# Two multi-head attentions on Trainium2: the queries in one tile, score products over 32 partitions

## The edit

`head_qT` becomes one tile of 128 partitions without slots or zeros, written by one ScalarE instruction for each pair of sequences; VectorE's part and the fill are gone. Each score product reads only the 32 partitions of its quad, of the queries and of the keys.

```diff
--- before.py
+++ after.py
@@ -508,7 +508,7 @@
         sb = chip.sb
         self.chip = chip
 
-        self.qT = sb("head_qT", [128, QUADS, COLS])
+        self.qT = sb("head_qT", [128, COLS])
         self.largest = sb("head_largest", [128, 2, HEADS // 2])
         self.below = sb("head_below", [128, 2, HEADS // 2, KEYS])
         self.powers = sb("head_powers", [128, 2, HEADS // 2, SPAN])
@@ -517,19 +517,18 @@
         self.inverse = sb("head_inverse", [128, 2, HEADS])
         self.out = sb("head_out", [128, SEQS, DIM])
         self.outT = sb("head_outT", [128, COLS])
-        (self.filled, self.q_made, self.q_by_act, self.q_by_vector, self.scores_ready,
+        (self.filled, self.q_made, self.q_ready, self.scores_ready,
          self.largest_ready, self.below_ready, self.powers_ready, self.powers_turned,
          self.powersT_ready, self.heads_summed, self.sums_taken, self.inverse_ready,
          self.heads_out_ready, self.heads_turned, self.heads_outT_ready, self.projected) = (
             chip.sem(f"head_{t}") for t in (
-                "filled", "q_made", "q_by_act", "q_by_vector", "scores_ready", "largest_ready",
+                "filled", "q_made", "q_ready", "scores_ready", "largest_ready",
                 "below_ready", "powers_ready", "powers_turned", "powersT_ready", "heads_summed",
                 "sums_taken", "inverse_ready", "heads_out_ready", "heads_turned", "heads_outT_ready",
                 "projected"))
 
     def fill(self, pool):
         nc = self.chip.nc
-        nc.gpsimd.memset(self.qT[:, :, :], 0.0).then_inc(self.filled, 1)
         nc.gpsimd.memset(self.powers[:, :, :, KEYS:SPAN], 0.0).then_inc(self.filled, 1)
 
 
@@ -579,16 +578,16 @@
     def scores(self, pe, i):
         chip, buf = self.chip, self.buf
         j, half = divmod(i, 2)
-        pe.wait_ge(buf.q_by_act, nth(self.run, j // PAIR))
-        pe.wait_ge(buf.q_by_vector, nth(self.run, j // PAIR))
+        pe.wait_ge(buf.q_ready, nth(self.run, j // PAIR))
         pe.wait_ge(self.context.own_ready, j + 1)
         if i >= 2:
 
             pe.wait_ge(self.scores_taken, i - 1)
         for quad in (2 * half, 2 * half + 1):
+            rows = slice(32 * quad, 32 * quad + 32)
             last = chip.nc.tensor.matmul(chip.bank[:, self.SCORES + quad, 0:QUAD * KEYS],
-                                         buf.qT[:, quad, seq(j)],
-                                         self.context.own_kT[:, j, :, :]
+                                         buf.qT[rows, seq(j)],
+                                         self.context.own_kT[rows, j, :, :]
                                          .rearrange("p h k -> p (h k)"), start=True, stop=True)
         last.then_inc(buf.scores_ready, 1)
 
@@ -651,25 +650,11 @@
         last.then_inc(buf.projected, 1)
 
 
-    def take_q_by_act(self, act, g):
+    def take_q(self, act, g):
         chip, buf = self.chip, self.buf
         act.wait_ge(buf.q_made, nth(self.run, g))
-        for quad in range(QUADS // 2):
-            rows = slice(32 * quad, 32 * quad + 32)
-            last = chip.nc.scalar.activation(buf.qT[rows, quad, cols(g)],
-                                             chip.bank[rows, self.turn_bank(g), cols(0)],
-                                             ACT.Identity, bias=self.w["b_q"][rows, :])
-        last.then_inc(buf.q_by_act, 1)
-
-    def take_q_by_vector(self, dve, g):
-        chip, buf = self.chip, self.buf
-        dve.wait_ge(buf.q_made, nth(self.run, g))
-        for quad in range(QUADS // 2, QUADS):
-            rows = slice(32 * quad, 32 * quad + 32)
-            last = chip.nc.vector.tensor_scalar(buf.qT[rows, quad, cols(g)],
-                                                chip.bank[rows, self.turn_bank(g), cols(0)],
-                                                self.w["b_q"][rows, :], None, ALU.add)
-        last.then_inc(buf.q_by_vector, 1)
+        chip.nc.scalar.activation(buf.qT[:, cols(g)], chip.bank[:, self.turn_bank(g), cols(0)],
+                                  ACT.Identity, bias=self.w["b_q"]).then_inc(buf.q_ready, 1)
 
     def take_heads(self, act, g):
         chip, buf = self.chip, self.buf
@@ -721,7 +706,7 @@
             self.context.make_k(pe)
             self.project_q(pe, 0)
             self.context.make_v(pe, 0)
-        pe.wait_ge(buf.filled, 2)
+        pe.wait_ge(buf.filled, 1)
         if not self.follows:
             for i in range(2):
                 self.scores(pe, i)
@@ -747,8 +732,7 @@
                     self.project_q(pe, 1)
                 else:
 
-                    pe.wait_ge(buf.q_by_act, nth(self.run, PAIRS[-1]))
-                    pe.wait_ge(buf.q_by_vector, nth(self.run, PAIRS[-1]))
+                    pe.wait_ge(buf.q_ready, nth(self.run, PAIRS[-1]))
             self.aside.aside(pe, "tensor", i)
             sum_values(i, 1)
             if i == 0 and self.follows:
@@ -785,10 +769,9 @@
         if not self.follows:
             chip.take_turned(act, self.p, 0, self.turn_bank(0))
             self.context.take_k(act)
-            act.wait_ge(buf.filled, 1)
-            self.take_q_by_act(act, 0)
+            self.take_q(act, 0)
             chip.take_turned(act, self.p, 1, self.turn_bank(1))
-            self.take_q_by_act(act, 1)
+            self.take_q(act, 1)
         exps(0)
         for i in range(self.UNITS):
             take_powers(i, 0)
@@ -823,12 +806,9 @@
 
         if not self.follows:
             self.w.wait(dve)
-            dve.wait_ge(buf.filled, 1)
-            self.take_q_by_vector(dve, 0)
             chip.normalise(dve, self.p, 1)
             self.softmax(dve, 0)
             self.context.take_v(dve, 0)
-            self.take_q_by_vector(dve, 1)
             self.softmax(dve, 1)
             for c in range(1, self.CHUNKS):
                 self.context.take_v(dve, c)
@@ -839,9 +819,7 @@
         for i in range(1, self.UNITS):
             if i + 2 < self.UNITS:
                 self.softmax(dve, i + 2)
-            if i == 1 and self.follows:
-                self.take_q_by_vector(dve, 1)
-            elif i == 6:
+            if i == 6:
                 self.add(dve, 0)
             elif i == 7:
                 chip.normalise(dve, self.p + 1, 0)
@@ -998,7 +976,7 @@
             elif k == 27:
                 chip.take_turned(act, self.p + 1, 0, BESIDE)
             elif k == 29:
-                self.after.take_q_by_act(act, 0)
+                self.after.take_q(act, 0)
         self.after.aside.square(act)
         take_out(1)
         chip.load_table(self.next_table)
@@ -1048,8 +1026,6 @@
                 add(0)
             elif step == 11:
                 chip.normalise(dve, self.p + 1, 0)
-            elif step == 14:
-                self.after.take_q_by_vector(dve, 0)
         self.after.softmax(dve, 0)
         add(1)
 
```

## The program it belongs to

```python
xn = layernorm(x)                                  # 128 tokens x 128
q = xn @ Wq.T + bq                                 # 16 heads of 8
k, v = ctx @ Wk.T + bk, ctx @ Wv.T + bv            # 77 keys
for h in range(16):
    s = q[:, 8*h:8*h+8] @ k[:, 8*h:8*h+8].T / sqrt(8)      # 128 x 77 (clipped and masked in layer 2)
    out[:, 8*h:8*h+8] = softmax(s) @ v[:, 8*h:8*h+8]
x = x + out @ Wo.T + bo
```

## The kernel as it stood

| | us |
|---|---|
| median of 3 runs | 253.01 (252.62 to 255.64) |
| profiled execution, time of its own | none recorded |
| profiled execution, span of the slowest core | 250.5 |
| spans of the 8 cores | 245.9 to 250.5 |
| PE busy | 229.9 (92%) |
| DVE busy | 152.0 (61%) |
| ACT busy | 103.4 (41%) |
| POOL busy | 52.5 (21%) |

### Profiler output for the unedited kernel

How to read it: one execution, slowest core, us unless ns; L and a number is a source line. 1 busy time by engine, 2 the same in 40 slices (tenths; PEclk the granted TensorE clock), 3 DMA queues, 4 the chain that set the end, 5 groups by cost and what they waited for, 6 DMA issues and landing times.

```text
span 250.5 us, 3809 instructions; the slowest of 8 cores (245.9 to 250.5 us)
## 1 busy us (share of the span) xinstructions
PE 229.9 (92%) x1332; PEld 174.0 (69%) x1332; DVE 152.0 (61%) x473; ACT 103.4 (41%) x269; POOL 52.5 (21%) x85
## 2 busy tenths in 40 slices
PE   6689999999999799999999399989999998999995
PEld 4467898878878587989666222378787876478773
DVE  2477574577686788643249742256666667735582
ACT  2234445544346555652365000125665751341312
POOL 7470400110010343411116000022121212162020
PEclk9799999999999999995899755899999999999999
DMA  5999200000000000000000000000000000000001
GB/s 124 275 304 343 78 0 4 1 0 3 0 0 1 3 0 0 3 1 0 3 0 1 0 0 0 0 3 0 0 3 0 0 4 0 1 0 3 0 1 44
DMA packets 3836, 7.53 MB, mean 30 GB/s; under 512 B 1307, under 2 KB 2715, under 8 KB 3432
## 3 DMA queue, kind: packets, MB, share of 16 engines
q1 hardware_dynamic: 3816, 7.28, 9.6%
HBM read 7.01 MB, written 0.26 MB: 29 GB/s over the span
## 4 chain that ended last, share of the span: by engine, by line
PE 67%; DVE 16%; ACT 6%; issue 4%; DMA 3%; POOL 1%; SPq 1%; POOLq 0%; ACTq 0%; DVEq 0%
PE bank L712 8%; PE bank L589 7%; PE bank L930 5%; PE bank L1187 5%; PE bank L911 5%; PE bank L211 4%; PE bank L698 4%; DMA x_stream<-in_x 3%; PE bank L1861 3%; ACT slots_powers L1632 2%; PE bank L1162 2%; PE bank L1876 2%; PE bank L1177 2%; PE bank L449 2%; PE bank L1501 1%
## 5 line engine op out<-in xcount | busy, mean ns | idle before, releaser
L211 PE MATMUL bank<-idle 128*128 128x256 bf16 x292 | 39.2, 291 | 1.0 <-POOL minus_half L355 1.0
L211 PEld LDWEIGHTS bank<-idle 128*128 128x128 bf16 x292 | 30.2, 104 | 7.4 <-POOL minus_half L355 1.0
L240 POOL TENSOR_TENSOR ln_rstd<-ln_shifted_var,minus_half 128x2 f32<-128x2 f32 x16 | 11.2, 703 | 106.3 <-DVE ln_shifted_var L234 106.3
L712 PEld LDWEIGHTS bank<-x_v,head_powersT 128*128 128x128 f32 x192 | 25.2, 200 | 2.1 <-DVE x_v L463 0.6
L712 PE MATMUL bank<-x_v,head_powersT 128*128 128x36 f32 x192 | 25.8, 278 | 0.5 <-DVE x_v L463 0.4
L774 ACT COPY head_powersT<-bank 128x384 f32<-128x384 f32 x32 | 15.3, 481 | 22.7 <-PE bank L698 22.4
L589 PE MATMUL bank<-x_own_kT,head_qT 128*128 128x308 f32 x64 | 19.3, 426 | 1.4 <-POOL x_own_kT L434 0.9
L981 ACT ACTIVATE wide<-bank,w_tree_in 128x256 f32<-128x256 f32 (+1 forms) x32 | 13.5, 472 | 14.3 <-DVE tree_decide L1015 14.3
L698 PE MATMUL bank<-w_x,head_powers 128*128 128x128 f32 x96 | 16.4, 284 | 2.6 <-issue 1.8
L911 PE MATMUL bank<-xnT,w_tree_in 128*128 128x256 f32 (+1 forms) x64 | 17.2, 385 | 0.2
L283 DVE TENSOR_TENSOR x_stream<-bank,x_stream 128x256 f32<-128x256 f32 x14 | 5.9, 423 | 18.0 <-PE bank L650 9.2
(11 more groups left out here) (233 smaller groups left out, 428.8 us busy)
## 6 DMA issues: line engine op xcount, KB each, us to landing
w_moe<-in_moe SPq DMA_DIRECT2D x1, 1176.0 KB, 18.4
w_tree_in<-in_tree_in SPq DMA_DIRECT2D x1, 1029.0 KB, 11.3
w_tree_out<-in_tree_out SPq DMA_DIRECT2D x1, 1024.0 KB, 14.7
w_gated<-in_gated SPq DMA_DIRECT2D x1, 584.0 KB, 19.2
w_slots<-in_slots SPq DMA_DIRECT2D x1, 580.0 KB, 15.5
w_x<-in_x SPq DMA_DIRECT2D x1, 451.0 KB, 5.5
w_masks<-in_masks SPq DMA_DIRECT2D x1, 399.8 KB, 12.4
w_x<-in_x SPq DMA_DIRECT2D x1, 387.0 KB, 7.6
```

The source lines that it names most:

```text
L211: self.nc.tensor.matmul(self.bank[:, bank, cols(0)], self.idle[:, :], self.idle[:, 0:1].broadcast_to([128, PAIR * TOK]), start=True, stop= ...
L712: last = nc.tensor.matmul(bank[:, self.SUMS, self.WIDTH * part:self.WIDTH * (part + 1)], buf.powersT[:, part, c * TOK:(c + 1) * TOK], self ...
```

## Timing with the edit

Change in run time: +12.1%.

| | us |
|---|---|
| before, same comparison | 253.18 median of 5 (252.62 to 255.64) |
| after | 286.93 median of 5 (283.74 to 295.63) |
| ratio after / before | 1.121, 95% interval 1.112 to 1.130 |
| profiled execution after | 286.55, span of the slowest core 284.8 |
| spans of the 8 cores after | 260.2 to 284.8 (before 245.9 to 250.5) |

The kernel is 12% slower: 34 us lost where the prediction had 0.7 gained.

The account below looks back on a forecast made before the run. The prediction took TensorE to set the pace in both attentions. From 253.0 us it took 1.8 for the shorter query copy and added 1.1 for the 32-row products: 252.3 us, range 248.0 to 255.5.

Parts of the forecast that it names:

- the contraction over 32 rows: Score products of both attentions: switches less overlapping records, net +0.08 us a pair, +1.1 us for about 14 pairs.
- the shape changes: Around each score pair, TensorE going into 32-row products and back: 0.17 us a switch, +0.34 us a pair.
- the overlap: Within a score pair, quad one's second record runs beside quad two's first: three slots of 0.26, -0.26 us a pair.
- the copy: Query copy, one write for four: first attention some 1.3 us earlier, second saves 0.5 us; -1.8 us.
- The rivals named: Two other outcomes for the score pairs: 256.0 us (slower by over 2%: 0.07) and 246.3 us (faster by over 2%: 0.17).
- The slower ending: Score pairs do not overlap at all: +4.8 less 1.8, 256.0 us; slower by over 2% given 0.07.
- The faster ending: Score products overlap fully, switches cost half: -4.9 us, 246.3 us; faster by over 2% given 0.17.

## Looking back

### Why the prediction was wrong

**The granted clock was left out.** The prediction gave the contraction over 32 rows a price of +1.1 us, the shape changes less the overlap. It added up durations from rows at the full clock and took that clock as given: it was 1.00 through nearly all of both attentions before. That is the step that failed; the fall of the clock was put at nothing without a reason. The main cause of the measured 12% is that TensorE's granted clock falls from 1.00 to 0.50 (from 2.4 to 1.2 GHz) in both attentions on most cores, once the score products work only 32 of the 128 rows; the kernel went from 253.18 to 286.93 us. With this part of the change alone, the old query tile and its four copies kept, the kernel took 288.68 us against 255.11 before on the same chip; with the other part alone, 250.37 (there the full-height products mix the quads, so only its time counts). A steady unit of 3.88 us became 6.96 at the lower clock. Seen at the first product of the next layer the slowest core was 19 us late after the first attention (67.0 instead of 48.1 us); at the first product of line 1187 (1163 after), in the layer behind the second attention, it was 33.9 us late (167.8 instead of 133.9 us), and at the end of its span 34.3 us. All but 0.4 us of the loss is there before that layer's second half.

The kernel before held a sign that its clock was not to be taken as given. The first line in its page's list of costliest groups is no part of the result: 292 products of an idle tile, 39.2 us busy, by a helper named `keep_clock` that is called towards the end of each attention and in other layers.

```profile
L211 PE MATMUL bank<-idle 128*128 128x256 bf16 x292 | 39.2, 291 | 1.0 <-POOL minus_half L355 1.0
```

**It is not the switching, the overlap or the copy.** With two changes of shape added to each unit of the kernel before, mean clocks stayed at 0.953 to 0.973 and the time was 257.39 us. With 32 rows but no overlap the clock still fell, and the kernel took 300.8 us. With full-size products of no use added ahead of each pair, the changed kernel went from 286.93 to 272.98 us, and in the profiled execution all eight cores kept 0.94 to 1.00 in the first attention and six of the eight ended by 251.2 us. So taking rows away from the score products, and nothing else in the change, lowers the clock, and full-size work added beside them brings part of it back. What it is in the rows that the clock follows stays open. With 64 rows instead of 32 it fell too, on seven of eight cores (301.3 us).

The Trainium skill, "TensorE: Matmul & The Clock Gate", section "Part 1: The HAM clock gate (the "warmup" mystery)", says that the clock is gated to half or full rate by how busy TensorE has been. The two levels are the ones seen here. But the profile's busy time was 28.00 of 28.00 us where the clock stood at 0.50 and 27.75 where it stood at 1.00; so what the profile counts as busy does not tell the level here, and the measurement decides.

**The change of shape was priced right.** The prediction took 0.17 us a switch from the one-row bias products, 0.34 for in and out. With 32-row products that could not overlap, at full clock, a unit grew by 0.34 us (3.88 to 4.22). The page "TensorEngine Tiling (Array Packing)" of the Trainium skill, section "Key Properties", says that changing the tiling mode drains TensorE. The 0.34 us agrees in that a change costs time; that it is a drain no run here shows.

**The overlap was mis-sized.** The prediction had three slots where four stood, -0.26 us a pair, reasoning that the two records of one product must follow each other. Measured at full clock: the four records take 0.72 us with the two quads on different rows and 1.23 on the same rows, -0.51, the full overlap of two products. Net of the switches a unit is 0.17 us shorter at the same clock, where +0.08 was predicted. By estimate 14 such units make -2.4 us in place of +1.1, so this error would have made the kernel faster than forecast. The Trainium skill, "TensorE: Matmul & The Clock Gate", section "Part 3: Packing small matmuls — row/col tiling", says that products on different row groups run at the same time, starting some 4 ns apart. The 0.51 us agrees with the overlap; the 4 ns no run here shows.

**The copy was right in kind, small in size.** Predicted -1.8 us. The copy alone gave 250.37 us, -2.8 against the 253.18 of the main comparison; to the runs of before on its own chip the ratio is 0.979 (0.969 to 0.988), so -3 us or more. The two cores whose clock stayed at 1.00 from 13 to 50 us issue the first product of the next layer at 46.4 and 47.1 us, where the three such cores before had 47.7 to 48.1. In the second attention the wait of 0.48 us ahead of one score pair is gone, and on core 0 that pair follows the one before it after 3.42 us instead of 4.06, where 0.5 had been put down.

**The rivals named did not cover it.** The slower ending was put at 256.0 us, with pairs that don't overlap. The pairs did overlap. The faster ending, 246.3 us, had the full overlap, which came, and switches at half their price, which did not. At full clock the two parts together look like a small gain: the two cores that kept their clock from 22 to 50 us issued the first product of the next layer at 45.6 and 46.2 us, where the cores before had 47.7 to 50.8. No run shows the whole kernel at that clock.

### What to carry to other kernels

A product that leaves rows of the array out saves no time by itself (a pair that can't overlap took 1.23 us with 32 or 64 rows and 1.04 with 128), and it may cost the clock for everything around it: zeros in a full-height operand can be the cheaper way to skip them. Before shrinking the largest products of a stretch that runs at the full granted clock, price the stretch at half of it too (here 3.88 against 6.96 us a unit); the clock row of the profile is the first to read after such a change, since the busy row stays at nine tenths. The two parts of such a change are worth timing apart: here the copy was the gain and the products the loss. That gain can't simply be kept, since without the zeros full-height products mix the quads.

### What the runs showed of the hardware

- TensorE busy 28.00 of 28.00 us can stand at a granted clock of 0.50. With score products of 32 rows eight of eight cores fell in at least one attention, with 64 rows seven of eight; with 128 rows the stretch from 22 to 50 us had 0.94 to 1.00 on all eight before, and 0.89 to 1.00 with the copy alone.
- Whether a core falls differs from core to core for one program: with 64 rows one core ended at 249.7 us and another at 297.4; with the full change two kept 1.00 from 22 to 50 us and had 0.69 and 0.68 from 110 to 140 us. It changes from run to run too: with 64 rows one and the same core took 250.1 us in one run and 299.5 in another.
- In the second attention three full-size products of an idle tile in each unit held six cores and lost two in the profiled execution. What exactly the clock follows, how 32 rows and 64 differ in it, and why those two cores fell stay open; no run here separates them.
- Two float32 products on different rows overlap in full (1.23 to 0.72 us for four records of 308 columns), although each is two records on the same rows. Going from full-height products to 32 or 64 rows and back costs 0.34 us at full clock, 0.19 in and 0.15 back.
